# A two-block gated attention kernel: its static plan made anew, with DMA transfers in one queue

### What is the reference?

```python
x = x + tanh(g_xattn[0]) * cross_attention(layernorm(x), ctx)   # 16 heads of 8
x = x + tanh(g_ffn[0])   * dag(layernorm(x))                     # 6 nodes, each self-attention, 8 heads of 16
x = x + tanh(g_xattn[1]) * cross_attention(layernorm(x), ctx)
x = x + tanh(g_ffn[1])   * moe(layernorm(x))                     # 64 experts, top 8, and a shared one

for c in range(6):                       # dag
    q = ew[c, 0] * (nodes[in_q] @ We[eq] + be[eq])
    k = ew[c, 1] * (nodes[in_k] @ We[ek] + be[ek])
    v = ew[c, 2] * (nodes[in_v] @ We[ev] + be[ev])
    nodes[c] = act_w[c] * mha(q, k, v, Wq[c], Wk[c], Wv[c], Wo[c]) + q
return layernorm(nodes[5])
```

### What was edited?

The scheduler now lets DMA steps wait for each other: they are served in the order in which they become ready, and the queue is free from 8.6 us on. A DMA step has two numbers, how long it holds the queue and how long it takes to land. Several costs are set anew, and the loads of the three selection tables, until now issued behind the first edge load, are steps with a semaphore each. Node 3 takes its value product in groups of 2 tiles, not 4. All priorities and the seed are replaced. No matmul or vector instruction is added or changed.

```diff
-PVB = {'X': 4, 'F': 4, 'F3': 4, 'F4': 4, 'F5': 2, 'X1': 1}
+PVB = {'X': 4, 'F': 4, 'F3': 2, 'F4': 4, 'F5': 2, 'X1': 1}
...
-def dma(us):
-
-    return 'DMA', us, us
+DMA_FROM = 8.6
+
+
+def dma(busy, us):
+
+    return 'DMA', busy, us
...
-                work[('kw',) + k], work[('kr',) + k] = [('SP', 1.4, 1.4), dma(2.6 if w > 128 else 1.8)], [('SP', .45, .45), dma(6.0 if w > 128 else 3.0)]
+                work[('kw',) + k], work[('kr',) + k] = [('SP', 1.4, 1.4), dma(2.0, 2.8) if w > 128 else dma(.6, 1.4)], [('SP', .4, .4), dma(4.4, 5.3) if w > 128 else dma(1.3, 2.9)]
     for c in range(NN):
-        work['load_f', c] = [('SP', .9, .9), dma(5.0)]
+        work['load_f', c] = [('SP', .9, .9), dma(1.25, 2.9)]
...
-            work['qw', 'F', c, t], work['qr', 'F', c, t] = [('SP', 1.4, 1.4), dma(1.5)], [('SP', .45, .45), dma(2.8)]
+            work['qw', 'F', c, t], work['qr', 'F', c, t] = [('SP', 1.4, 1.4), dma(.6, 1.35)], [('SP', .4, .4), dma(.8, 2.3)]
...
+    work['load_sel', 'K'], work['load_sel', 'Q'], work['load_sel', 'R'] = [('SP', .45, .45), dma(1.5, 3.1)], [('SP', .45, .45), dma(1.5, 3.1)], [('SP', .45, .45), dma(5.0, 6.6)]
...
 TURNS = [
-    ('F', 0, 1), ('F', 4, 0), ('F', 3, 0), ('F', 1, 1), ('F', 0, 2), ('F', 0, 0), ('F', 2, 0), ('F', 1, 0),
...
+    ('X', 0, 2), ('F', 1, 1), ('X', 0, 3), ('F', 1, 2), ('F', 2, 2), ('F', 1, 0), ('F', 2, 1), ('F', 3, 0),
...
-SEED, NOISE = 5507, 0.5
+SEED, NOISE = 7735, 0.5
...
-    ends, starts, order, free, idle, tiled = {}, {}, {}, {}, {}, [False, False]
+    ends, starts, order, free, idle, tiled = {}, {}, {}, {'DMA': DMA_FROM}, {}, [False, False]
...
-            at = max(when, free.get(engine, 0.0) if engine != 'DMA' else 0.0)
+            at = max(when, free.get(engine, 0.0))
...
-        at, _, s_, i = min((j for j in jobs if j[0] <= first + WINDOW), key=lambda j: (-9 if j[3] and j[2][0] in MISC + SCORES[1:] else turn[j[2]] + lift(j[2]), j[1], j[0], str(j[2])))
+        at, _, s_, i = min((j for j in jobs if j[0] <= first + WINDOW), key=lambda j: (ready[j[2:]], 0) if engine == 'DMA' else (-9 if j[3] and j[2][0] in MISC + SCORES[1:] else turn[j[2]] + lift(j[2]), j[1], j[0], str(j[2])))
...
-                    pe.wait_ge(sems['load_selk'], 16)
+                    pe.wait_ge(sems['load_selK'], 16)
...
-                    if c == 0:
-                        sp.dma_start(SELK, c_selk_f).then_inc(sems['load_selk'], 16)
-                        sp.dma_start(SELQ[:, :, :, :], c_selq_f).then_inc(sems['load_sel_f'], 16)
-                        sp.dma_start(KAFS[MROW:KROWS, :, :, :], c_sel_f).then_inc(sems['load_sel_f'], 16)
+                elif k == 'load_sel':
+                    dst, source = {'K': (SELK, c_selk_f), 'Q': (SELQ[:, :, :, :], c_selq_f), 'R': (KAFS[MROW:KROWS, :, :, :], c_sel_f)}[s_[1]]
+                    sp.dma_start(dst, source).then_inc(sems['load_sel' + s_[1]], 16)
```

More of the change, by code:

```diff
@@ L147, in pool @@
 def pool(*ops):
-    busy = sum(0.00114 * n + 0.26 for n in ops) + 0.08 * (len(ops) - 1)
+    busy = sum(0.0013 * n + 0.25 for n in ops) + 0.08 * (len(ops) - 1)
     return 'Pool', busy, busy
-def dma(us):
-    return 'DMA', us, us
+DMA_FROM = 8.6
+def dma(busy, us):
+    return 'DMA', busy, us
 def all_steps():
@@ L214, in all_steps @@
     for j in range(24):
-        work['load_moe', j] = [('SP', .45, .45), dma(.9)]
-    work['load_small',], work['load_sel_e',] = [('SP', 2.7, 2.7), dma(2.0)], [('SP', .45, .45), dma(3.0)]
+        work['load_moe', j] = [('SP', .45, .45), dma(.7, 2.9)]
+    work['load_small',], work['load_sel_e',] = [('SP', 3.2, 3.2), dma(2.5, 3.5)], [('SP', .45, .45), dma(2.7, 4.5)]
+    work['load_sel', 'K'], work['load_sel', 'Q'], work['load_sel', 'R'] = [('SP', .45, .45), dma(1.5, 3.1)], [('SP', .45, .45), dma(1.5, 3.1)], [('SP', .45, .45), dma(5.0, 6.6)]
     work['ones',], work['tg',], work['xg',] = [('Pool', 5.0, 5.0)], [act(4)], [dve(128, 128)]
@@ L233, in needs @@
     if k in ('qx', 'qw'):
-        return [query_step(*a[0:3])] + ([('qx',) + a[0:3] + (a[3] - 1,)] if k == 'qx' and a[3] else [])
+        return [query_step(*a[0:3])] + ([('load_sel', 'Q')] if k == 'qx' else []) + ([('qx',) + a[0:3] + (a[3] - 1,)] if k == 'qx' and a[3] else [])
     if k == 'qr':
@@ L256, in needs @@
         made = ('s', kind, c, t, g) if kind == 'X' else ('mT', kind, c, t, g)
-        return [made] + ([('vb' if kind == 'F' else 'xv', c)] if (g, kt) == (0, 0) and c != NN - 1 else [])
+        return [made] + ([('load_sel', 'R')] if kind == 'F' else []) + ([('vb' if kind == 'F' else 'xv', c)] if (g, kt) == (0, 0) and c != NN - 1 else [])
     if k == 'pv':
@@ L277, in needs @@
     if k == 'kx':
-        return [('ks',) + a[0:3]] + ([('kx',) + a[0:3] + (0,)] if a[3] else [])
+        return [('ks',) + a[0:3], ('load_sel', 'K')] + ([('kx',) + a[0:3] + (0,)] if a[3] else [])
     if k in ('ks', 'kw'):
@@ L354 @@
 LOADED = {('ls', 'X0', 0): 3.5, ('ls', 'X0', 1): 6.3, ('ls', 'X0', 2): 6.3, ('ls', 'X0', 3): 6.3, ('kb', 'X', 0, -1): 5.0, ('xT', 'X0', 0): 5.3, ('xv', 0): 8.4, ('tg',): 8.6, ('xb', 0, 0): 7.0,
-          ('load_f', 0): 7.5, ('prep', 0): 12.0, ('prepb', 0): 12.0, ('xv', 1): 12.0, ('kb', 'X', 1, -1): 12.0}
+          ('load_f', 0): 6.7, ('load_sel', 'K'): 6.7, ('load_sel', 'Q'): 6.7, ('load_sel', 'R'): 6.7, ('prep', 0): 12.0, ('prepb', 0): 12.0, ('xv', 1): 12.0, ('kb', 'X', 1, -1): 12.0}
 TURNS = [
[3 rows of a table removed]
[3 rows of a table added]
 ]
@@ L364 @@
 LIFT = {
[14 rows of a table removed]
-    'prep': -4.0, 'prep 1': -3.5, 'prep 3': 0.4, 'prep 4': -0.1, 'prep F0': 0.4, 'prep F4': 3.4, 'prep F5': -0.9, 'prepb': 27.3, 'prepb 1': 1.7,
[16 rows of a table removed]
-}
-WINDOW = 0.08
-SEED, NOISE = 5507, 0.5
[13 rows of a table added]
+    'prep 4': -4.7, 'prep F0': 2.0, 'prep F2': 1.7, 'prep F3': 2.0, 'prep F4': 1.5, 'prepb': 18.1, 'prepb 0': -0.8, 'prepb 1': -8.2, 'prepb 2': 8.7,
[15 rows of a table added]
+}
+WINDOW = 0.1
+SEED, NOISE = 7735, 0.5
 OPENING, FIRST_GAP, FIRST_EACH = 4, 5.2, 0.5
@@ L714, in flamingo @@
         OT = BANK[7]
-        names = ['load_x', 'load_own', 'load_q', 'load_q1', 'load_k', 'load_k1', 'load_o', 'load_selk', 'load_idb', 'load_m', 'load_ln', 'load_sel_f', 'load_sel_e', 'ones', 'filler_set', 'xg_ready', 'x_final', 'ready', 'dve_step', 'pool_step', 'tg_ready',
+        names = ['load_x', 'load_own', 'load_q', 'load_q1', 'load_k', 'load_k1', 'load_o', 'load_selK', 'load_selQ', 'load_selR', 'load_idb', 'load_m', 'load_ln', 'load_sel_e', 'ones', 'filler_set', 'xg_ready', 'x_final', 'ready', 'dve_step', 'pool_step', 'tg_ready',
                  'log_done', 'sig_done', 'gu_written', 'silu_done', 'h_done', 'w_ready', 'wt_written', 'wt_copied', 'wb_written', 'ht_done',
@@ L811, in emit @@
                     if g == 0:
-                        pe.wait_ge(sems['load_sel_f'], 32)
+                        pe.wait_ge(sems['load_selQ'], 16)
                         W('q_split_' + splitter(made), made)
@@ L863, in emit @@
                     else:
-                        pe.wait_ge(sems['load_sel_f'], 32)
+                        pe.wait_ge(sems['load_selR'], 16)
                         mt = ('mT', kind, c, t, g)
```

### What did one profiled run look like?

The page is one execution under the profiler, slowest core; times in us unless marked ns, Lnnn a source line. Parts: engine busy times, 40 slices in busy tenths (PEclk is TensorE's granted clock), DMA queues, the critical chain, the costliest instruction groups (busy, mean ns, idle before and its releaser), DMA issues. The chain is left out here.

```text
span 254.9 us, 7373 instructions; the slowest of 8 cores (244.4 to 254.9 us)
## 1 busy us (share of the span) xinstructions
PE 225.8 (89%) x2748; PEld 180.4 (71%) x2748; DVE 160.7 (63%) x431; ACT 144.3 (57%) x304; POOL 58.1 (23%) x104
## 2 busy tenths in 40 slices
PE   6996999987999994999996998979998888879996
PEld 5684788985887761766765875676776775569995
DVE  4794578879994392749961299918478145255372
ACT  3373575335998724586885757857777704342300
POOL 4123035835126225301700245000000020000000
PEclk9999799999999998699997999979999999979999
DMA  5899106654683775855378024740150000000000
GB/s 145 157 214 261 45 9 131 145 137 125 201 220 79 197 162 131 268 131 163 131 127 221 20 68 134 182 142 3 15 237 3 3 0 0 3 0 3 1 3 10
DMA packets 25746, 26.92 MB, mean 106 GB/s; under 512 B 14056, under 2 KB 19816, under 8 KB 25096
## 3 DMA queue, kind: packets, MB, share of 16 engines
q1 hardware_dynamic: 25600, 26.32, 39.7%
q10 hardware_dynamic: 112, 0.13, 0.2%
HBM read 19.89 MB, written 6.55 MB: 104 GB/s over the span
## 5 line engine op out<-in xcount | busy, mean ns | idle before, releaser
L1262 DVE TENSOR_REDUCE nm<-bank 128x1 f32<-128x512 f32 x88 | 55.3, 683 | 19.1 <-PE bank L844 19.0
L1113 ACT ACTIVATE pt<-bank 128x512 f32<-128x512 f32 x112 | 59.3, 606 | 5.6 <-PE bank L870 4.7
L870 PE MATMUL bank<-qaf,kaf 104*128 104x128 bf16 x480 | 38.2, 231 | 4.3 <-issue 2.5
L870 PEld LDWEIGHTS bank<-qaf,kaf 104*128 104x128 bf16 x480 | 32.1, 104 | 11.2 <-issue 7.3
L844 PE MATMUL bank<-kaf,qaf 96*128 96x512 bf16 x88 | 26.7, 402 | 4.8 <-issue 4.5
L888 PE MATMUL bank<-pt,vf 128*32 128x128 f32 x896 | 30.6, 276 | 0.2 <-issue 0.2
L888 PEld LDWEIGHTS bank<-pt,vf 128*32 128x32 f32 x896 | 22.8, 110 | 4.9 <-issue 1.7
L1415 POOL TENSOR_TENSOR rstd<-ve,neghalf 128x1 f32<-128x1 f32 x11 | 6.5, 589 | 78.3 <-DVE ve L1168 63.6
L1096 ACT ACTIVATE qaf<-bank 8x512 bf16<-8x512 bf16 x30 | 17.7, 590 | 10.2 <-PE bank L856 9.7
L1265 DVE TENSOR_REDUCE ft<-bank 128x4 f32<-128x512 f32 x32 | 20.3, 682 | 1.5 <-PE bank L850 1.5
L1288 DVE RECIPROCAL rec<-bank 128x8 f32<-128x8 f32 (+1 forms) x20 | 4.4, 218 | 24.6 <-PE bank L895 24.4
(11 more groups left out here) (166 smaller groups left out, 428.2 us busy)
## 6 DMA issues: line engine op xcount, KB each, us to landing
kaf<-k_parts SPq DMA_DIRECT2D x5, 768.0 KB, 7.4
edge<-in_f_edges SPq DMA_DIRECT2D x6, 384.0 KB, 12.4
qaf<-q_parts SPq DMA_DIRECT2D x11, 192.0 KB, 3.3
wg<-in_moe_gate SPq DMA_DIRECT2D x8, 256.0 KB, 5.5
wu<-in_moe_up SPq DMA_DIRECT2D x8, 256.0 KB, 7.3
edge<-in_moe_down SPq DMA_DIRECT2D x8, 256.0 KB, 5.9
k_parts<-kp SPq DMA_DIRECT2D x5, 384.0 KB, 3.2
k_parts<-kp SPq DMA_DIRECT2D x5, 256.0 KB, 4.1
```

Of the source, the lines that this page charges most:

```text
L870: last = pe.matmul(bank[:, P * r:P * r + P], kk[0:KROWS, h, P * kt:P * kt + P], q[0:KROWS, h, :], start=True, stop=True)
L1113: act.activation(pt(s_)[:, :, :], bank[:, :].rearrange("p (a t) -> p a t", a=4), ACT.Exp, scale=float(DH[kind]) ** -0.5).then_inc(sems['ex ...
L1262: dve.tensor_reduce(m[:, h:h + 1], bank[:], AX.X, ALU.max, negate=True).then_inc(sems[read(s_)], 1)
```

### What were the times without the change?

| What | Before |
|---|---|
| Time, median of 3 runs (lowest to highest) | 255.93 us (255.32 to 258.18) |
| Time of the profiled execution | 256.65 us |
| Its span, slowest core (all cores) | 254.9 us (244.4 to 254.9) |
| TensorE busy | 225.8 us, 89% |
| VectorE, ScalarE, GpSimd busy | 160.7, 144.3, 58.1 us |
| DMA queue of the transfers | 26.32 MB, 39.7% of 16 engines' span |
| Granted TensorE clock, core 3 | 0.960 |

### What was predicted before the run?

TensorE was taken to bound the planned part. The sum was 255.9 - 1.5 (tables) - 3.0 (90 to 120 us: idle and clock) - 0.5 (fillers) + 1.0 (misjudgements) = 251.9 us; predicted 252 us, range 246 to 258.5 us.

### Faster or slower?

Run time went down by 4.4%.

The changed kernel took 245.71 us (median of 4 runs, 244.4 to 245.76), beside 256.47 us for the kernel before in the same job (255.32 to 258.18): a ratio of 0.956, 95% interval 0.948 to 0.964. The profiled execution took 244.4 us; its slowest core, core 7, has a span of 242.6 us, and the eight cores lie between 237.5 and 242.6 us. In some executions one half of the chip was disturbed: a median is over all executions, a ratio and its interval leave the disturbed ones out.

What follows compares the result with a forecast made beforehand.

Steps and rivals of the forecast that it cites:

- TensorE bounds, only idle time, fillers and clock can be won: Planned part: TensorE busy 225.85 of 255 us; reordering can only win back 29.15 us idle, fillers and lower-clock time.
- Fillers: Outside the two named stretches: the new order changes many small things, worth about 0.5 us of filler matmuls.
- The selection tables as own steps, 1.5 us at the start: 12 to 30 us: tables issued later or between edge loads shorten the first edge products' wait, gaining 1.5 us.
- Idle time of 90 to 120 us, 2 us: 90 to 120 us: TensorE idles 5.04 us, fitting late key reads; other tiles moved there win about 2 us.
- The clock, 1 us: 90 to 120 us: TensorE's granted clock is 0.89; moving other tiles there wins 1 us of clock.
- 1 us lost to the new plan's misjudgements: Against the gains: one unit's value step in smaller groups and the new plan's own misjudgements cost about 1 us.

### Why the direction was right and the size was wrong

**The main cause.** The kernel before lost some 11 us to the order of SyncE's transfers: TensorE stood still at steps whose transfers had not landed, and ran at half the clock behind many of these stalls. Editing only SyncE's order in it, edges ahead of the selection tables and expert weights paced behind the last key and query read, took it from 257.1 to 245.0 us (ratio 0.952, 0.943 to 0.962), as much as the whole change (256.5 to 245.7 us). The same edit gave the changed kernel 1.4 us (245.7 to 244.3, from two jobs). On eight cores TensorE had 27 gaps of 1.5 us or more before, 8 with that edit, and 1 after the change; of the 27, 16 ended when an edge load or a query read landed, and 8 lay inside a group of matmuls without a wait, where late instructions are the likeliest reading. The change did not clear the queue (18 of 24 expert loads still go out before the last query read); its new order has other matmuls at those moments.

**TensorE bounds, only idle time, fillers and clock can be won: right.** Its idle time on the slowest core fell by 6.9 us and its busy time, at the higher clock, by 5.1. Fillers gave nothing (70 matmuls before, 72 after), where 0.5 us was forecast.

**The selection tables as own steps, 1.5 us at the start: wrong mechanism, right place.** Three tables went out ahead of most edge loads, and were expected to go later and let the edges through. Idle time from 12 to 30 us did fall, from 2.55 to 0.09 us, 2.5 us, but not by that. SyncE's timeline of the kernel after (core 7) has them where they were, ahead of the edges of node 1:

```profile
8.03 0.43 SPq L1464 DMA_DIRECT2D wu<-in_c_selk_f  x1
8.50 0.49 SPq L1464 DMA_DIRECT2D kaf<-in_c_sel_f  x1
9.04 0.41 SPq L1464 DMA_DIRECT2D selqf<-in_c_selq_f  x1
9.49 0.61 SPq L1460 DMA_DIRECT2D edge<-in_f_edges  x1
```

The wait went because TensorE came to those products when the edges were there. TensorE's timeline before (core 3), and after (core 7):

```profile
20.65 0.79 PE L832 MATMUL bank<-km,xqt 128*128 128x308 f32 x2
23.61 0.91 PE L798 MATMUL bank<-edge 128*128 128x128 f32 x6 [2.17 <-DMA node_w<-in_f_nodes]
```

```profile
23.50 0.60 PE L864 MATMUL bank<-q_consts,xs 128*77 128x128 f32 x4
23.93 0.83 PE L800 MATMUL bank<-edge 128*128 128x128 f32 x6
```

Both start them near 24 us; the kernel after has worked until then. That the stretch was named rightly is in part luck. Really moving the tables, alone, took the kernel before from 256.4 to 253.1 us.

**Idle time of 90 to 120 us, 2 us: right in size, its reading right in part.** It fell from 5.04 to 3.25 us, 1.8 us. The 4.5 us in front of score matmuls without a releaser were read as idle time of this stretch and as late key reads. Only 2.3 us of them lie in it (1.85 and 0.46); the other 2.17 us stand at 165 us. The two long ones end when a query read lands. That transfers were late was right.

**The clock, 1 us: the term that was mis-sized, the step that failed.** The forecast looked for clock in one stretch, 90 to 120 us, and gave it 1 us; on the profiled slowest cores clock was worth 5.1 us in all. On that core of the kernel before stalls of 2 to 4 us stood at 21, 96 to 100, 134.6 and 165 us, and behind each the granted clock was 0.50 for 3.4 or 6.8 us. Even the expert stage, whose code is the same, ran faster: its first 80 gate and up matmuls took 10.63 us in the chain that ended last before, and 9.13 us after. Around its start five of the eight cores of the kernel before have 3.4 us at 0.50, and one core of the kernel after; why is not shown. The Trainium skill, "TensorE: Matmul & The Clock Gate", section "HAM oscillation — how this bites in real kernels", says that waits for DMA can drop the clock again and again, so that they cost more than their length; the trace of that core agrees, with 0.50 over the 3.4 us behind the 2.17 us wait for a query read at 165 us; on four other cores the wait for the edges had no low clock behind it. The rows of those 80 matmuls, before and after (start us, length us):

```profile
226.51 10.63 PE bank L986 x80
```

```profile
215.75 9.13 PE bank L988 x80
```

**Stalls after 120 us: left out.** The sum had only the stretches 12 to 30 and 90 to 120 us. The 2.54 us stall at 134.6 us, the 2.17 us at 165 us and the low clock behind both were not counted. From 120 to 180 us TensorE's idle time fell from 6.46 to 2.91 us and its clock rose from 0.94 to 1.00 (length, TensorE's busy time and count first, the clock third from the end), before and after:

```profile
120.00:150.00 30.00, 26.87 (x389) 21.11 (x387) 17.69 (x42) 20.64 (x42) 7.70 (x12) 0.94 0.45 113
150.00:180.00 30.00, 26.67 (x394) 19.81 (x393) 22.05 (x52) 22.76 (x46) 6.00 (x8) 0.94 0.36 106
```

```profile
120.00:150.00 30.00, 27.79 (x370) 19.55 (x371) 23.52 (x58) 21.86 (x44) 9.34 (x16) 1.00 0.58 163
150.00:180.00 30.00, 29.30 (x499) 21.72 (x498) 20.17 (x52) 25.18 (x53) 0.00 (x0) 1.00 0.28 96
```

**1 us lost to the new plan's misjudgements: not seen.** Up to the transpose in front of the expert stage the new plan is 15.9 us short of the chip, the old one 29.4. The forecast of a gain held, its 252 us was 6.3 us too high, and 245.7 us lies just under the range of 246 to 258.5 us.

**What of the change does it.** Neither half: the new priorities in the old scheduler took 284.9 us and the old priorities in the new one 280.6 us. Only together do they give an order whose waits fit the chip. The priorities were found for one scheduler, so this does not tell what the queue in the plan is worth by itself; a new search in the old scheduler was not tried, nor which of the new costs matters most.

### What carries over to other kernels?

Where a static plan slips against the chip (here 29.4 us before the change), lay planned and measured starts side by side, and look for the transfer that lands at the end of each gap of the busiest engine, also where the profile names no releaser. Before a whole order is planned anew, move bulk loads that are needed last behind the small reads that an engine waits for, and spread them out; here that was worth as much as the new plan. Price a stall of the matmul engine with the low clock that can stand behind it, and tune priorities only in the model that they will run with.

### What did the runs show of the hardware?

- TensorE can stop inside a group of matmuls that waits for no semaphore. In the kernel before it does so on all eight cores between the second and third of the same four score products, for 1.4 to 4.5 us; on core 3 that is 2.54 us, 1.2 us with the expert loads paced, and 0.6 us with the edges moved too. When 24 loads of 256 KB went out in one lump, a stop of 6.31 us stood inside a value group. The likeliest reading is that its own instructions came late: on each of the eight cores the stop ended 1.2 to 1.6 us behind the end of a 16 KiB packet of the larger instruction queue, whenever it had begun. The transfers of the kernel before list that queue (packets, MB, share of 16 engines):

```profile
q8 instruction: 23, 0.38, 0.6%
```

  The Trainium skill, "Runtime: NRT & Kernel Launch", section "Instruction fetch mechanics", says that an engine fetches its instructions in blocks of 16 KiB over a DMA queue of its own, mostly hidden; 0.38 MB in 23 packets agree with the block, and most of them pass without a stop, but on this reading the 2.54 us were not hidden. No run changed the fetch alone, so this cause is not shown.
- Tables ahead of the edge loads doubled the time that these took to land, 12.4 against 5.9 us in the kernel before and 12.2 against 6.0 us in the kernel after. The share of busy DMA engines over the stretch 12 to 30 us was 0.81 with the tables ahead and 0.69 with them behind in the first, 0.75 and 0.81 in the second: a busy share does not say who is served first.
- Gaps differ from core to core, and the time is that of the slowest: the eight cores of one execution of the kernel before lie between 244.4 and 254.9 us, those of the kernel after between 237.5 and 242.6 us.
